# Attention scores in two fp32r parts, with even and odd heads in different row halves of TensorE

### Which function is being tuned?

```python
q = apply_rope((x @ wq + bq).reshape(B, S, 16, 16))
k = apply_rope((x @ wk + bk).reshape(B, S, 16, 16))
v = (x @ wv + bv).reshape(B, S, 16, 16)
scores = einsum('bhqd,bhkd->bhqk', q, k) / sqrt(16)
attn = softmax(scores + causal, axis=-1)
out = einsum('bhqk,bhkd->bhqd', attn, v).reshape(B, S, 256) @ wo + bo
...
x = x + 0.5 * ffn(layernorm(x))
x = x + attention(layernorm(x))
x = x + 0.5 * ffn(layernorm(x))
```

### Which lines change?

Q and k are split into two fp32r parts rather than three bf16 ones, and three products of parts (48 rows) replace six (96 rows). Two rows, not three, carry the negated maximum. Even heads lie in partitions 0 to 49, odd heads in 64 to 113, so that the matmul of a head takes one half of the array's rows. The list of maxima alternates between odd and even heads. The causal mask, which was one matmul over 128 rows, becomes two over 64 rows, in the half of its head. The passes that made the third part go away.

```diff
-Q_PARTS = (0, 0, 0, 1, 1, 2)
-K_PARTS = (0, 1, 2, 0, 1, 0)
+Q_PARTS = (0, 0, 1)
+K_PARTS = (0, 1, 0)
 STACK = HD * len(Q_PARTS)
-ROWS = STACK + 3
+ROWS = STACK + 2
+HALF = P // 2
+PAIRS = GH // 2
...
 def max_units(tiles):
...
+    found = ([], [])
+    for t in range(2):
+        for q in tiles:
+            for c in range(q // 4 + 1):
+                cols = min(C, P * (q + 1) - C * c)
+                n = 2 if 2 * cols <= C else 1
+                found[t].extend((tuple(range(h, h + 2 * n, 2)), q, c, cols) for h in range(t, GH, 2 * n))
+    return [unit for both in zip(found[1], found[0]) for unit in both]
...
+    for far, near in ((K_ID2, K_ID), (K_MASK2, K_MASK)):
+        k[:, far:far + P] = np.roll(k[:, near:near + P], P // 2, axis=0)
...
-        STQ = [sb(f"STQ{i}", [ROWS, GH, SEQ], BF16) for i in range(2)]
-        STK = [sb(f"STK{i}", [ROWS, GH, SEQ], BF16) for i in range(2)]
+        STQ = [sb(f"STQ{i}", [P, PAIRS, SEQ], F32R) for i in range(2)]
+        STK = [sb(f"STK{i}", [P, PAIRS, SEQ], F32R) for i in range(2)]
...
-            nc.scalar.activation(PT[:, i % 3, 1, :], QS[:, i % 3, :], ACT.Copy).then_inc(at["p2"], 1)
-
-        def part3_pool(pool, b, i):
-            pool.wait_ge(at["p2"], 8 * b + i + 1)
-            nc.gpsimd.tensor_tensor(PT[:, i % 3, 2, :], QS[:, i % 3, :], PT[:, i % 3, 1, :], ALU.subtract).then_inc(at["p3"], 1)
+            nc.vector.tensor_tensor(PT[:, i % 3, 1, :], QC[:, i % 2, :], PT[:, i % 3, 0, :].bitcast(F32), ALU.subtract).then_inc(at["low"], 1)
...
+            t = heads[0] % 2
+            rows, half = slice(t * HALF, t * HALF + STACK), slice(t * HALF, t * HALF + HALF)
             for k, h in enumerate(heads):
-                ins = nc.tensor.matmul(o[:, k, :], STQ[g % 2][0:STACK, h, q * P:q * P + P], STK[g % 2][0:STACK, h, c * C:c * C + cols],
+                ins = nc.tensor.matmul(o[:, k, :], STQ[g % 2][rows, h // 2, q * P:q * P + P], STK[g % 2][rows, h // 2, c * C:c * C + cols],
                                        start=(k == 0), stop=not diag and k == len(heads) - 1, skip_group_check=True)
             if diag:
-                mask = MASK16[:, :].unsqueeze(1).to_broadcast([P, len(heads), P])
-                ins = nc.tensor.matmul(o[:, :, cols - P:cols], ID16[:, :], mask, start=False, stop=True, skip_group_check=True)
+                for one, mask in ((ID16, MASK16), (FAR_ID16, FAR_MASK16)):
+                    ins = nc.tensor.matmul(o[:, :, cols - P:cols], one[half, :],
+                                           mask[half, :].unsqueeze(1).to_broadcast([HALF, len(heads), P]), start=False,
+                                           stop=(one is FAR_ID16), skip_group_check=True)
...
-            ins = nc.tensor.matmul(STB[n % 2][:, 0:cols], STK[g % 2][0:ROWS, h, j * P:j * P + P],
-                                   STQ[g % 2][0:ROWS, h, q0:q0 + cols], start=True, stop=not DIAG[p])
+            t = h % 2
+            rows, half = slice(t * HALF, t * HALF + ROWS), slice(t * HALF, t * HALF + HALF)
+            ins = nc.tensor.matmul(STB[n % 2][:, 0:cols], STK[g % 2][rows, h // 2, j * P:j * P + P],
+                                   STQ[g % 2][rows, h // 2, q0:q0 + cols], start=True, stop=not DIAG[p])
             if DIAG[p]:
-                ins = nc.tensor.matmul(STB[n % 2][:, 0:P], MASK16[:, :], ID16[:, :], start=False, stop=True)
+                for one, mask in ((ID16, MASK16), (FAR_ID16, FAR_MASK16)):
+                    ins = nc.tensor.matmul(STB[n % 2][:, 0:P], mask[half, :], one[half, :], start=False, stop=(one is FAR_ID16))
             ins.then_inc(at["st"], 1)
```

More of the change, by code:

```diff
@@ L36, with max_column @@
 NEG = -1e30
-Q_PARTS = (0, 0, 0, 1, 1, 2)
-K_PARTS = (0, 1, 2, 0, 1, 0)
+Q_PARTS = (0, 0, 1)
+K_PARTS = (0, 1, 0)
 STACK = HD * len(Q_PARTS)
-ROWS = STACK + 3
+ROWS = STACK + 2
+HALF = P // 2
+PAIRS = GH // 2
+def max_column(h, q):
+    return h % 2 * PAIRS * TPB + h // 2 * TPB + q
 PIECES = [(c, j, max(0, P * j - C * c), C - max(0, P * j - C * c)) for c in range(2) for j in range(4 * (c + 1))]
@@ L70 @@
 VPAD = 32 - VW
-K_ID, K_LT, K_MASK, K_IOTA, K_OFF = 0, P, 2 * P, 3 * P, 3 * P + NE
+K_ID, K_LT, K_MASK, K_ID2, K_MASK2, K_IOTA = 0, P, 2 * P, 3 * P, 4 * P, 5 * P
+K_OFF = K_IOTA + NE
 K_ROW = K_OFF + TOPK * TPB
@@ L133, in build @@
         acc = [nc.dram_tensor(f"token_sum{n}", [TOK + CAP, D], F32, kind="Internal").ap() for n in range(2)]
-        qkd = nc.dram_tensor("qk_parts", [NB, 3, 2, D, SEQ], BF16, kind="Internal").ap()
-        md = nc.dram_tensor("max_rows", [3, GH * TPB, P], BF16, kind="Internal").ap()
+        qkd = nc.dram_tensor("qk_parts", [NB, 2, 2, D, SEQ], F32, kind="Internal").ap()
+        md = nc.dram_tensor("max_rows", [2, GH * TPB, P], F32, kind="Internal").ap()
         X = sb("X", [P, NB * TPB, D], F32)
@@ L148, in build @@
         MASK16 = sb("MASK16", [P, P], BF16)
+        FAR_ID16 = sb("FAR_ID16", [P, P], BF16)
+        FAR_MASK16 = sb("FAR_MASK16", [P, P], BF16)
         ONES16 = sb("ONES16", [P, P], BF16)
@@ L215, in build @@
         QC = sb("QC", [P, 2, C], F32)
-        PT = sb("PT", [P, 3, 3, C], BF16)
+        PT = sb("PT", [P, 3, 2, C], F32R)
         MX = sb("MX", [P, 2, P], F32)
-        MR = sb("MR", [GH * TPB, P], F32)
-        M3 = sb("M3", [GH * TPB, 3, P], BF16)
+        M3 = sb("M3", [GH * TPB, 2, P], F32R)
         OT = sb("OT", [P, 2, C], F32)
@@ L243, in build @@
         x_back, last = [sem(f"x_back{b}") for b in range(2)], sems("last", "copied rows added first")
-        at = sems("att", "rope_in const qkv qb swap cos sin rot p1 low p2 p3 parts_out0 parts_out1 parts_out2 v_ps vn v stk_in00 stk_in01 stk_in10 stk_in11 "
-                         "mx_ps mx_red m_link m_done m3_link m3 m_out m_row st exp pv ot b7 b7_free a_link biased")
+        at = sems("att", "rope_in const qkv qb swap cos sin rot p1 low ones parts_out0 parts_out1 parts_out2 v_ps vn v stk_in00 stk_in01 stk_in10 stk_in11 "
+                         "mx_ps mx_red m_link m_done m3_link m_out m_row st exp pv ot b7 b7_free a_link biased")
         passed = sem("passed")
@@ L755, in qk_dve @@
             r = QS[:, i % 3, :]
-            dve.wait_ge(at["p3"], 8 * b + i + 1)
+            dve.wait_ge(at["rot"], 8 * b + i + 1)
             gate(dve, at["qb"], 8 * b + i + 1)
@@ L780, in part1_act @@
         def part1_act(act, b, i):
-            act.wait_ge(at["rot"], 8 * b + i + 1)
+            act.wait_ge(at["rot"], 3 + 8 * b + i + 1)
             if i < 3:
@@ L790, in low1_dve @@
             dve.wait_ge(at["p1"], 8 * b + i + 1)
-            nc.vector.tensor_tensor(QS[:, i % 3, :], QC[:, i % 2, :], PT[:, i % 3, 0, :], ALU.subtract).then_inc(at["low"], 1)
-        def part2_act(act, b, i):
-            act.wait_ge(at["low"], 2 + 8 * b + i + 1)
-            nc.scalar.activation(PT[:, i % 3, 1, :], QS[:, i % 3, :], ACT.Copy).then_inc(at["p2"], 1)
-        def part3_pool(pool, b, i):
-            pool.wait_ge(at["p2"], 8 * b + i + 1)
-            nc.gpsimd.tensor_tensor(PT[:, i % 3, 2, :], QS[:, i % 3, :], PT[:, i % 3, 1, :], ALU.subtract).then_inc(at["p3"], 1)
+            nc.vector.tensor_tensor(PT[:, i % 3, 1, :], QC[:, i % 2, :], PT[:, i % 3, 0, :].bitcast(F32), ALU.subtract).then_inc(at["low"], 1)
         def v_pe(b, i, bk):
@@ L824, in part_sync @@
             m, h, c = QK[i]
-            sp.wait_ge(at["p3"], 3 + 8 * b + i + 1)
+            sp.wait_ge(at["low"], 2 + 8 * b + i + 1)
             sp.dma_start(qkd[bass.ds(b, 1), :, m, h * P:h * P + P, c * C:c * C + C].rearrange("o a p n -> p (o a) n"),
-                         PT[:, i % 3, :, :]).then_inc(at[f"parts_out{i % 3}"], 16)
+                         PT[:, i % 3, :, :].bitcast(F32)).then_inc(at[f"parts_out{i % 3}"], 16)
         def parts_sync(sp, b, first, end):
@@ L831, in parts_sync @@
                 part_sync(sp, b, i)
-        STACKED = 16 * 2 * len(Q_PARTS)
+        STACKED = 16 * 2 * 2 * len(Q_PARTS)
         def stack_sync(sp, b, g, half):
@@ L843, in stack_sync @@
                     src = qkd[bass.ds(b, 1), part, m, g * GH * HD:(g + 1) * GH * HD, cols]
-                    sp.dma_start(buf[g % 2][HD * r:HD * r + HD, :, cols],
-                                 src.rearrange("o (h r) n -> r (o h) n", h=GH)).then_inc(at[f"stk_in{g % 2}{half}"], 16)
+                    src = src.rearrange("o (h t r) n -> t r (o h) n", h=PAIRS, t=2)
+                    for t in range(2):
+                        sp.dma_start(buf[g % 2][t * HALF + HD * r:t * HALF + HD * r + HD, :, cols].bitcast(F32),
+                                     src[t]).then_inc(at[f"stk_in{g % 2}{half}"], 16)
         def maxrow_sync(sp, b, g):
             u = 4 * b + g
-            sp.wait_ge(at["m3"], u + 1)
-            sp.dma_start(md.rearrange("a p n -> p a n"), M3[:, :, :]).then_inc(at["m_out"], 16)
+            sp.wait_ge(at["b7_free"], 1 + b7_use(b, g, "m") + 1)
+            sp.dma_start(md.rearrange("a p n -> p a n"), M3[:, :, :].bitcast(F32)).then_inc(at["m_out"], 16)
             sp.wait_ge(at["m_out"], 16 * u + 16)
```

(43 more changed lines are left out.)

### Where does the old version spend its time?

The page is one execution under the profiler, slowest core; times in us unless marked ns, Lnnn a source line. Parts: engine busy times, 40 slices in busy tenths (PEclk is TensorE's granted clock), DMA queues, the critical chain, the costliest instruction groups (busy, mean ns, idle before and its releaser), DMA issues. The chain is left out here.

```text
span 1793.1 us, 31511 instructions
## 1 busy us (share of the span) xinstructions
PE 1516.4 (85%) x10048; PEld 1088.7 (61%) x10048; DVE 1112.8 (62%) x2539; ACT 786.2 (44%) x1690; POOL 722.0 (40%) x629
## 2 busy tenths in 40 slices
PE   2427999999983789999988998999963999999996
PEld 2416888888972334435544554444432888888895
DVE  4573555555534868778987799777634654455552
ACT  1112444444421155665655566656542344444441
POOL 1673555555525303401350336030133455555562
PEclk9958999999996689999989999999985999999998
DMA  9327333433214401221122312231112433333441
GB/s 328 135 89 220 90 94 94 94 72 86 48 22 143 123 27 32 90 73 38 46 64 63 105 35 70 74 109 48 33 47 94 118 94 94 91 88 91 94 92 64
DMA packets 129706, 157.35 MB, mean 88 GB/s; under 512 B 15419, under 2 KB 118405, under 8 KB 129488
## 3 DMA queue, kind: packets, MB, share of 16 engines
q1 hardware_dynamic: 105408, 122.33, 21.6%
q0 software_dynamic: 24192, 33.69, 9.8%
HBM read 92.45 MB, written 68.85 MB: 90 GB/s over the span
## 5 line engine op out<-in xcount | busy, mean ns | idle before, releaser
L990 ACT ACTIVATE PR<-bank 128x512 f32<-128x512 f32 (+3 forms) x768 | 350.6, 491 | 224.9 <-PE bank L980 166.6
L930 DVE TENSOR_REDUCE MX<-bank 128x1 f32<-128x512 f32 (+3 forms) x608 | 366.0, 654 | 85.0 <-PE bank L919 52.4
L647 POOL DMA_INDIRECT token_sum<-YS,GOAL x120 | 203.2, 1693 | 318.7 <-ACT YS L538 268.9
L563 DVE CAST HH<-GE 128x512 fp32r<-128x512 f32 x256 | 117.4, 459 | 330.7 <-ACT GE L522 327.7
L491 PE MATMUL bank<-W2H,HH 128*128 128x256 f32 x1024 | 291.5, 285 | 17.5 <-DVE HL L565 17.5
L522 ACT ACTIVATE GE<-bank 128x512 f32<-128x512 f32 x256 | 152.4, 600 | 336.4 <-PE bank L478 319.2
L491 PE MATMUL bank<-W2L,HH 128*128 128x256 f32 x1024 | 290.5, 284 | 0.0
L491 PE MATMUL bank<-W2H,HL 128*128 128x256 f32 x1024 | 289.6, 283 | 0.0
L977 PE MATMUL bank<-STQ,STK 99*128 99x512 bf16 (+3 forms) x768 | 250.6, 338 | 20.5 <-ACT PR L990 12.9
L915 PE MATMUL bank<-STK,STQ 96*128 96x512 bf16 (+3 forms) x768 | 238.6, 348 | 20.6 <-DVE MX L930 15.2
L491 PEld LDWEIGHTS bank<-W2H,HH 128*128 128x128 f32 x1024 | 193.9, 189 | 31.4 <-issue 18.3
(11 more groups left out here) (144 smaller groups left out, 2350.7 us busy)
## 6 DMA issues: line engine op xcount, KB each, us to landing
WRAW<-in_L_ffn_w_dram SPq DMA_DIRECT2D x32, 1024.0 KB, 8.8
XR<-expert_rows SPq DMA_DIRECT2D x32, 518.0 KB, 4.6
qk_parts<-PT SPq DMA_DIRECT2D x32, 384.0 KB, 2.6
STQ<-qk_parts SPq DMA_DIRECT2D x192, 64.0 KB, 2.1
STK<-qk_parts SPq DMA_DIRECT2D x192, 64.0 KB, 2.1
expert_rows<-ZERO SPq DMA_DIRECT2D x16, 518.0 KB, 9.2
token_sum<-X SPq DMA_DIRECT2D x8, 1024.0 KB, 6.0
X<-in_L_attn_x_dram SPq DMA_DIRECT2D x4, 1024.0 KB, 11.9
```

The lines of the kernel that those rows point to most:

```text
L563: nc.vector.tensor_copy(HH[:, f % 4, :], GE[:, f % 2, :]).then_inc(s["h_hi"], 1)
L647: nc.gpsimd.indirect_dma_start(out=acc[ph][:, :], out_offset=bass.IndirectOffsetOnAxis(ap=GOAL[:, k, t:t + 1], axis=0), in_=YS[k][:, t, :] ...
L930: nc.vector.tensor_reduce(rows, o, AX.X, ALU.max).then_inc(at["mx_red"], 1)
L990: nc.scalar.activation(PR[:, n % (2 * GH), 0:cols], STB[n % 2][:, 0:cols], ACT.Exp, scale=SCORE_SCALE).then_inc(at["exp"], 1)
```

### What were the times without the change?

| | before |
|---|---|
| median of 3 runs | 1796.1 us |
| the profiled execution's own time | 1794.92 us |
| its span in the trace | 1793.1 us |
| TensorE matmul busy (85% of the span) | 1516.4 us |
| TensorE weight load busy (61%) | 1088.7 us |
| VectorE busy (62%) | 1112.8 us |
| ScalarE busy (44%) | 786.2 us |
| GpSimd busy (40%) | 722.0 us |

### What did the forecast say?

TensorE was taken to set the pace in attention, with VectorE the next floor. Overlap savings less mask and shape costs and VectorE waits gave 9 us a batch, 36 us over four: 1760 us, 8 in 10 between 1705 and 1832.

### Did it help?

Slower: a run takes 11.5% more time than it did.

The changed kernel took 2004.7 us (median of 4 runs, 1993.7 to 2011.5) against 1798.0 us for the kernel before on the same chip: a ratio of 1.115, 95% interval 1.111 to 1.119. It is slower by some 207 us. The profiled execution took 2011.5 us, its span is 2009.5 us.

A forecast was written before the change was run, and what follows sets the result against it.

The forecast's parts named there:

- The sum: TensorE in attention, per batch: scores and maxima 288 x 0.22 = 63 us, 256 masks of 0.06 us 15 us more.
- The new type alone costs little: TensorE matmuls of 512 columns: fp32r takes about as long as bf16, 422 against 408 ns.
- Neighbours in different halves run side by side: TensorE queue in attention: overlapping all pairs would save about 31 us a batch; the order leaves about 24 us.
- The gain that I counted, 9 us a batch: Attention: TensorE gains about 10 us a batch; with waits on VectorE 9 us, over four batches 36 us.
- The second mask and the changes of array shape, 14 us a batch: Costs on TensorE per batch: second mask matmul, partly hidden, about 6 us; more changes of array shape about 8 us.
- some 30 places at 0.2 us: Projections and transposes now between array shapes: some 30 places a batch where the loader idles, about 8 us.
- VectorE as the next floor: Attention: VectorE, busy 135.0 us in 170, comes next behind TensorE, so only part of any TensorE saving reaches the end.
- The way to the other side: Halves do not overlap, 256 added masks cost 15 us a batch, extra shape changes: near 1850 us; slower given 0.29.

### Why was the prediction wrong?

The main cause of the slowdown is TensorE's clock: with fp32r matmuls on 48 to 50 of its 128 rows, TensorE spent long stretches of the attention stage at half clock. Over 660 us of attention the granted clock fell from 0.96 to 0.74, and steps that ran wholly at half clock took 400.7 us where the kernel before took 241.2 us; those 160 us are most of the 220 us lost in the two traces. The clock fell about as often as before, eleven times against ten in those 660 us, but stayed down for 29 us on average instead of 4.8. Each part alone costs little: with the type kept and full rows (the two heads of a pair contracted together) the kernel took 1837.0 us at a clock of 0.98; with the halves kept and two bf16 parts it took 1817.2 us at 0.93. Together they took 2004.7 us, against 1798.0 before. That the rows matter when the type is fp32r is shown most plainly with the mask matmuls deleted: 112 rows took 1809.1 us at a clock of 0.95, 48 to 50 rows 1952.2 us at 0.67, and in 48 steps at full clock in both the two took the same time, 190.2 and 190.5 us. With all heads in one half of the rows the clock rose nine times in the attention stage, each time at the end of a run of projections over all 128 rows, and at no other time. The Trainium skill, "TensorE: Matmul & The Clock Gate", Part 1, says that the throttled clock is the default and activity releases it. The trace agrees that there are two levels, 0.5 and 1.0 of the full clock; but here matmuls were in flight for 20.00 of 20.00 us at half clock, so being busy in the profile was not enough.

Point by point:

- *The clock was taken as given.* The sum priced a batch's scores and maxima at 0.22 us for 512 columns and its masks at 0.06 us, read where the clock was 0.99, and took savings from these prices without asking whether the new matmuls would keep that clock. This is the step that failed, a term left out. Over 660 us of attention 0.74 was granted instead. Four steps of a batch, with the same instructions each time, took 13.92 us at full clock and 23.72 us at half.
- *"The new type alone costs little" (422 ns against 408 ns for 512 columns).* Wrong, as a second and smaller term. Those 422 ns belong to projections, which stand behind other long matmuls. In the score queue an fp32r matmul stands behind a 128-column mask or behind the values, and its weight load takes about 0.19 us for 0.10, seemingly not covered by so short a neighbour: 317 to 338 ns from start to next start instead of 218 to 226. With full rows in fp32r, 168 steps at full clock took 614.3 us for 568.6. The same page of the Trainium skill, section "Weight-path perf modes", says that the fast weight load is on for loads of 128 weights in a type other than FP32. The loads at full clock, 97 ns in bf16 and 185 ns in fp32r, would fit that if fp32r counts as FP32 there, but no run here shows that it is their reason. Masks are not the only such place: with them left out, full rows in fp32r were still 33 us above the kernel before without masks, 21.0 of them in steps at full clock in both.
- *Neighbours in different halves run side by side.* Right: starts 0.00 to 0.02 us apart. The Trainium skill, same page, Part 3, says that matmuls on different row groups overlap; the trace agrees. The gain that I counted, 9 us a batch, was too large even where the clock held: with bf16 halves the steps at full clock went from 489.9 to 481.1 us, 9 us for about three batches (143 of 191 steps), and in fp32r halves and full rows took the same time at full clock.
- *The second mask and the changes of array shape, 14 us a batch.* Of these, 8 us stood for some 30 places at 0.2 us, which makes 6. Neither was measured by itself. With all mask matmuls deleted the kernel before gained 19 us and the changed kernel about 52, which leaves some 33 us for the added ones against the 24 that I counted over four batches; but the clock differs between these kernels too. Both lie inside the figure for the 67 steps at full clock in both kernels, which took 263.5 us for 251.2.
- *VectorE as the next floor.* It never came to bind; its busy time in 170 us fell from 135.0 to 105.4 us, and over the whole run it sat idle for 279.7 us before its reductions of maxima, 85.0 before, mostly until TensorE delivered.
- *The way to the other side* that I named (halves that do not overlap, near 1850 us) was the wrong mechanism: they overlap, and the time was 2005 us. That a slower kernel was given 0.29 is not to its credit. Its own terms, 15 us of masks and 8 us of shape changes over four batches, make about 1890 us, not 1850. Where overlap was truly taken away, by putting all heads in the lower half, the kernel took 2292.7 us at a clock of 0.60.

What stays open is why the clock comes back behind bf16 halves (0.93) and so slowly behind fp32r halves (0.74). That uncovered loads behind masks do it was tried and fell: without masks the changed kernel still took 1952.2 us at 0.67. Longer spacing alone is not it either: full rows and the lower half alone both take 0.32 us for a 512-column fp32r matmul behind a mask, at clocks of 0.98 and 0.60. At equal spacing the kernel that uses more rows kept the clock. What in the type tips the halves is not settled by these runs; bf16 with all heads in the lower half, which would part the type from the overlap, was not run.

### What carries over to other kernels?

Before halving the rows that a matmul uses, ask whether it will hold the granted clock, and read the clock by stretch in the first profile: a busy share near 100% hides it. Look not only at how often it falls but at how long it stays down, and at what ran when it came back. Where a trace has the same steps at two clocks, sorting steps by clock separates the price of the clock from that of the instructions. And take the cost of a type from matmuls that stand in the same place in the queue, behind equally short neighbours.

### What did the runs show of the hardware that was not expected?

- Half clock under full load: from 860 to 880 us of the changed kernel TensorE was busy 20.00 of 20.00 us at a granted clock of 0.50. With all heads in the lower half it was busy 162.67 of 163.00 us at 0.50.
- From 640 to 1300 us the clock fell ten times in the kernel before and eleven times in the changed one, but the mean stay at half clock grew from 4.8 to 29 us. With all heads in the lower half each of nine rises came at the end of six or twelve projections over all 128 rows.
- Neither half rows in bf16 (0.93) nor fp32r in full rows (0.98) cost much of the clock; both together brought it to 0.74, and one half alone to 0.60.
- An fp32r matmul of 512 columns took 317 ns to the next start behind a 128-column mask and 236 ns behind 512 columns; in bf16 it was 218 and 219 ns.
